# Third sequence's layernorm scalings over steps 28 to 31 and behind the walk, and one copy of z moved from ScalarE to VectorE

**Profile.** The page is one execution under the profiler, slowest core; times in us unless marked ns, Lnnn a source line. Parts: engine busy times, 40 slices in busy tenths (PEclk is TensorE's granted clock), DMA queues, the critical chain, the costliest instruction groups (busy, mean ns, idle before and its releaser), DMA issues.

```text
span 403.5 us, 8254 instructions
## 1 busy us (share of the span) xinstructions
PE 395.2 (98%) x2795; PEld 304.4 (75%) x2795; DVE 303.9 (75%) x1027; ACT 296.3 (73%) x828; POOL 279.9 (69%) x368
## 2 busy tenths in 40 slices
PE   7999989999999999999999999999999999999997
PEld 6788867777777777777778777777777777668886
DVE  4879589989888569899973888788748998554432
ACT  2565699887788678788883889888848878844564
POOL 5266159898999848988985788878837879952000
PEclk9999999999999999999999999999999999999999
DMA  6991000000000000000000000000043000001521
GB/s 202 266 291 52 2 1 2 2 1 2 2 0 2 0 2 2 0 2 2 1 2 2 0 2 0 2 2 0 3 104 106 2 0 2 2 1 37 146 79 54
DMA packets 23171, 13.93 MB, mean 35 GB/s; under 512 B 7069, under 2 KB 20954, under 8 KB 23130
## 3 DMA queue, kind: packets, MB, share of 16 engines
q1 hardware_dynamic: 22832, 13.27, 12.0%
q10 hardware_dynamic: 298, 0.13, 0.1%
HBM read 12.35 MB, written 1.05 MB: 33 GB/s over the span
## 4 chain that ended last, share of the span: by engine, by line
PE 90%; DVE 6%; POOL 2%; issue 0%; ACT 0%; POOLq 0%; DVEq 0%; ACTq 0%
PE bank L1352 17%; PE bank L1336 16%; PE bank L1323 15%; PE bank L1178 7%; PE bank L1091 6%; PE bank L1189 6%; PE bank L1362 5%; PE bank L1092 5%; PE bank L1093 5%; DVE prob L972 3%; PE bank L1205 2%; PE bank L1461 1%; POOL prob L480 1%; PE bank L1164 1%; PE bank L1111 1%; PE bank L1216 1%
## 5 line engine op out<-in xcount | busy, mean ns | idle before, releaser
L480 POOL TENSOR_TENSOR prob<-prob,row_rec 128x384 f32<-128x384 f32 (+3 forms) x256 | 176.1, 721 | 48.2 <-DVE row_rec L979 48.0
L672 ACT ACTIVATE prob<-prob,neg_max 128x128 f32<-128x128 f32 (+3 forms) x256 | 140.2, 549 | 28.7 <-DVE neg_max L972 28.7
L972 DVE CUSTOM_DVE_ANT_0 prob<-bank,mask 128x128 f32<-128x128 f32 (+3 forms) x256 | 109.4, 483 | 26.2 <-PE bank L1323 25.7
L1336 PE MATMUL bank<-ident,prob 128*128 128x128 f32 x640 | 84.8, 273 | 0.4 <-POOL prob L480 0.4
L1336 PEld LDWEIGHTS bank<-ident,prob 128*128 128x128 f32 x640 | 75.0, 141 | 12.4 <-DVE neg_max L972 0.8
L1352 PE MATMUL bank<-probT,v_sb 128*64 128x256 f32 (+3 forms) x512 | 76.0, 439 | 0.0
L988 DVE COPY probT<-bank 128x512 f32<-128x512 f32 (+1 forms) x96 | 56.5, 596 | 21.6 <-PE bank L1336 18.9
L1352 PEld LDWEIGHTS bank<-probT,v_sb 128*64 128x64 f32 x512 | 33.9, 136 | 42.8 <-issue 38.2
L682 ACT COPY probT<-bank 128x512 f32<-128x512 f32 (+1 forms) x96 | 48.1, 512 | 13.2 <-PE bank L1336 11.1
L672 ACT ACTIVATION_READ_ACCUMULATOR prob<-prob,neg_max 128x1 f32 x256 | 47.9, 187 | 0.0
L1323 PE MATMUL bank<-k_hi,q_lo 64*128 64x128 f32 (+3 forms) x256 | 44.9, 345 | 1.0 <-DVE q_lo L902 1.0
(11 more groups left out here) (133 smaller groups left out, 663.3 us busy)
## 6 DMA issues: line engine op xcount, KB each, us to landing
w_sb<-in_L_ffn_w SPq DMA_DIRECT2D x32, 256.0 KB, 4.3
out_x<-x_res SPq DMA_DIRECT2D x7, 128.0 KB, 1.8
x_res<-in_L_attn_resid_stream SPq DMA_DIRECT2D x2, 256.0 KB, 4.7
probT<-in_L_attn_W_q SPq DMA_DIRECT2D x1, 512.0 KB, 7.0
probT<-in_L_attn_W_k SPq DMA_DIRECT2D x1, 512.0 KB, 8.9
probT<-in_L_attn_W_v SPq DMA_DIRECT2D x1, 512.0 KB, 7.0
wo<-in_L_attn_W_o SPq DMA_DIRECT2D x1, 512.0 KB, 6.9
bv_row<-in_L_attn_b_v SPq DMA_DIRECT2D x1, 512.0 KB, 6.3
```

The lines of the kernel that those rows point to most:

```text
L480: pool.tensor_tensor(chunk, chunk, row_rec[:, p % 2, s:s + 1].broadcast_to([P, P * (qi + 1)]), ALU.mult).then_inc(prob_ready, 1)
L672: act.activation(chunk, chunk, ACT.Exp, bias=neg_max[:, p % 2, s:s + 1], scale=-1.0, accum_out=row_sum[:, p % 2, s:s + 1]).then_inc(exp_do ...
L972: dve.tensor_tensor_reduce(prob[:, p % 2, h, Q_AT[qi]:Q_AT[qi] + w], src, mask[:, S - w:S], -SCALE, BIG, ALU.add, ALU.min, neg_max[:, p % ...
L1336: ins = pe.transpose(bank[:, at + (qi - key) * P:at + (qi - key + 1) * P], prob[:, p % 2, h, Q_AT[qi] + key * P:Q_AT[qi] + (key + 1) * P], ...
```

**Old kernel.**

| what | value |
|---|---|
| time, median of 3 | 404.92 us (404.59 to 405.17) |
| the profiled execution: its time, its span | 405.37 us, 403.5 us |
| PE busy | 395.2 us (98%) |
| DVE, ACT, POOL busy | 303.9, 296.3, 279.9 us |
| PE in the chain that ended last | 90% (DVE 6%, POOL 2%) |
| granted TensorE clock, mean | 1.0 of full speed |

**Task.**

```python
x = x + 0.5 * ffn(layernorm(x))      # phase 0: inside ffn a second layernorm, a dense layer, 8 experts, a dense layer
x = x + attn(layernorm(x))           # phase 1: inside attn a second layernorm, q/k/v, causal softmax, z = P v, z W_o
x = x + 0.5 * ffn(layernorm(x))      # phase 2: needs layernorm(x) ("once") and layernorm(layernorm(x)) ("twice")
```

**Patch.** In place of four "once" scalings in step 28 and four "twice" scalings in step 29, DVE makes two "once" scalings in step 28, one in step 29, and the last one together with the first "twice" scaling in step 30. The other three "twice" scalings come behind the walk, after DVE has made the first half of the next block's front (`front_one(1, 0, 0)`). In step 31 the copy of z (pair 29) out of PSUM is made by DVE, ahead of its copy of the first transposes, and not by ACT; ACT's other copies of z stay where they were. A step's norm work is now a list, since step 30 has two entries.

```diff
--- before.py
+++ after.py
@@ -103,18 +103,20 @@
 
         return sum(1 for phase, _ in NORMS[:n] if phase != 1)
 
-    ALL, LOW, HIGH = range(TB), range(TB // 2), range(TB // 2, TB)
+    ALL, LOW, HIGH, LAST = range(TB), range(TB // 2), range(TB // 2, TB), range(TB - 1, TB)
     NORM_STEPS = {}
     for at, phase, b, stages in ((2, 1, 1, ((0, ALL), (2, ALL))),
                                  (5, 1, 3, ((0, ALL), (2, LOW), (2, HIGH))),
                                  (NP + 3, 2, 0, ((0, ALL), (1, LOW), (1, HIGH), (2, LOW), (2, HIGH))),
-                                 (3 * NP + 3, 2, 2, ((0, ALL), (1, ALL), (2, ALL)))):
+                                 (3 * NP + 3, 2, 2, ((0, ALL), (1, LOW), (1, range(2, 3)), (1, LAST)))):
         for i, (stage, tiles) in enumerate(stages):
-            NORM_STEPS[at + i] = (norm_of(phase, b), b, stage, tiles)
+            NORM_STEPS[at + i] = [(norm_of(phase, b), b, stage, tiles)]
+    NORM_STEPS[G - 2].append((norm_of(2, 2), 2, 2, range(1)))
+    TWICE_AT_EXIT = range(1, TB)
 
     def norm_work(g):
 
-        return NORM_STEPS.get(g)
+        return NORM_STEPS.get(g, [])
 
     with ExitStack() as ctx:
         def sb(name, shape, dt=F32):
@@ -519,9 +521,9 @@
                     pool.wait_ge(bo_in, 16)
                 if g in (3, 10, 14, 18):
                     add_bo((3, 10, 14, 18).index(g))
-                norm = norm_work(g)
-                if norm and norm[2] == 0:
-                    rstd(norm[0])
+                for n, _, stage, _ in norm_work(g):
+                    if stage == 0:
+                        rstd(n)
 
             walk(step)
             split_z(B - 1, NP - 2)
@@ -701,8 +703,7 @@
                     if g == 1 and s == 3:
                         qk_high(g * 2 + 3, k_hi, par, C_BK + nxt, K_BANK)
                         qk_high(g * 2 + 4, q_hi, par, C_BQ + nxt, Q_BANK)
-                z_last = G - 3 <= g < G - 1
-                if g >= 2 and not z_last:
+                if 2 <= g < G - 3:
                     evac_z(*before(b, p, 2))
                 if g - 1 in X_STEPS:
                     act.wait_ge(xin_ready, X_STEPS[g - 1] + 1)
@@ -710,7 +711,7 @@
                 if 1 < g < G - 1:
                     qk_high(g * 2 + 3, k_hi, par, C_BK + nxt, K_BANK)
                     qk_high(g * 2 + 4, q_hi, par, C_BQ + nxt, Q_BANK)
-                if z_last:
+                if G - 3 <= g < G - 1:
                     evac_z(*before(b, p, 2))
                 if g >= 1:
                     evac_pt(*before(b, p, 1), 1)
@@ -988,6 +989,13 @@
                 dve.tensor_copy(probT[:, p % 2, h, PT_AT[c]:PT_AT[c] + PT_WIDTH[c]], bank[:, 0:PT_WIDTH[c]]
                                 ).then_inc(pt_evac[0], 1)
 
+            def evac_z(b, p):
+
+                g = b * NP + p
+                dve.wait_ge(pv_done, g + 1)
+                dve.wait_ge(z_split, g - 1)
+                dve.tensor_copy(z_staged(g), ZT[:]).then_inc(z_ready, 1)
+
             def add_out(b):
 
                 dve.wait_ge(out_back, b + 1)
@@ -1018,13 +1026,13 @@
                     evac_side_v(0)
                 if g >= 2 and has_v(g - 1):
                     evac_v(g - 1)
+                if g == G - 1:
+                    evac_z(*before(b, p, 2))
                 if g == 1:
                     evac_pt(*before(b, p, 1), 0)
                     qk_low(g * 2 + 3, k_lo, k_hi, par, C_BK + nxt, K_BANK)
                     qk_low(g * 2 + 4, q_lo, q_hi, par, C_BQ + nxt, Q_BANK)
-                norm = norm_work(g)
-                if norm:
-                    n, nb, stage, tiles = norm
+                for n, nb, stage, tiles in norm_work(g):
                     if stage == 0:
                         if b >= 1:
                             dve.wait_ge(out_added, b)
@@ -1048,6 +1056,7 @@
             walk(step)
             evac_pt(B - 1, NP - 2, 4)
             front_one(1, 0, 0)
+            norm_twice(norm_of(2, 2), 2, TWICE_AT_EXIT)
             evac_pt(B - 1, NP - 1, 0)
             front_one(1, 0, 1)
             evac_pt(B - 1, NP - 1, 2)
```

**Estimate beforehand.** The prediction took TensorE to bound the kernel and summed 0.51 + 0.50 + 0.2 = 1.2 us off 404.92, or 403.7 us. Range 403.0 to 404.6 us; faster 0.75, same 0.20, slower 0.05.

**Outcome.** Run time stayed within half a per cent, down by 0.33%.

The changed kernel takes 403.31 us (403.11 to 403.60, 6 runs) against 404.81 us (404.07 to 405.18, 6 runs) before: 1.50 us less by the medians, a ratio of 0.9967 with a 95% interval of 0.9957 to 0.9977.

What follows compares the result with a forecast made beforehand.

Steps and rivals of the forecast that it cites:

- The two waits in the walk: Before the scores of steps 29 and 30: TensorE's waits for the low half of q go, 0.51 + 0.50 = 1.0 us.
- What was taken out of the two steps: DVE in steps 28 and 29: two and three of four scalings leave, about 0.95 us and about 1.3 us.
- Where the work went: DVE's gaps: two scalings, about 0.9 us, fit 1.42 us in step 30; three, about 1.4 us, fit 3.06 us later.
- The wait behind the walk: TensorE's 0.24 us wait after step 31 needs ACT's copy of the fourth transposes, behind z; about 0.2 us goes.
- DVE's own z copy: Step 31: fits mostly into DVE's waits, delays the reciprocals by under 0.2 us, which TensorE does not see.
- strongest way to a slower kernel: DVE's z copy, near 0.7 us, delays last copies and divisions; freed waits return for ACT's high q; slower 0.05.

**Why the prediction was right, and which of its terms were mis-sized.**

**The cause.** The change gains 1.5 us (403.31 against 404.81 us, ratio 0.9967, interval 0.9957 to 0.9977) because TensorE no longer waits for the low half of q at the end of steps 28 and 29, and, a smaller part, no longer waits for ScalarE behind the walk. With the scalings moved and the z copy left on ScalarE, the stretch from step 28 to the first product with v behind the walk is 1.19 us shorter than before; with the z copy moved alone, 0.27 us; with both, 1.48 us.

**The two waits in the walk.** The prediction took TensorE's waits of 0.51 and 0.50 us before the scores of steps 29 and 30 as what could be gained, since DVE would be ready earlier by more than that. Right in mechanism, and slightly too small: step 28 went from 9.52 to 8.88 us and step 29 from 8.74 to 8.18 us, 0.64 and 0.56 us. The idle time that a trace shows before a matmul is counted from the modelled end of the one before, and without a wait the matmuls overlap: in the changed kernel the transposes of step 28 run from 322.12 to 323.59 us and the scores start at 323.52 us. So a removed wait gave back its idle time and the overlap of some 0.07 us. In step 28 the last transposes also took 1.47 us and not 1.53 us.

**What was taken out of the two steps.** The prediction counted 0.95 us less in step 28 and 1.3 us less in step 29. It was 1.16 us (1.93 to 0.77 us) and 1.24 us (1.76 to 0.52 us). Neither set the time: what was gained is the wait, not the work removed.

**Where the work went.** The prediction said that two scalings fit into DVE's gap of 1.42 us in step 30, and three into one of 3.06 us behind the walk, for 0.9 and 1.4 us. They fit, and step 30 stayed at 8.18 us; but both were dearer than forecast. In step 30 the two took 1.12 us and the gap shrank to 0.37 us, and behind the walk the three took 2.43 us in place of 1.4 us and left 0.42 us. They were done at 350.22 us, 0.66 us before TensorE began the group of transposes that has their tiles. The forecast took the mean price of step 28 (1.93 us for four), where the scalings ran beside GpSimd divisions of 0.41 and 0.62 us; the three behind the walk ran beside longer ones of 1.04 and 0.83 us and a cast of 0.61 us. This term of the prediction was mis-sized by 1.0 us, and that had no consequence only because the gap was wide enough for the true price too. That the gaps are limits was seen with all four second scalings in step 30: a new wait of 0.35 us for the low half of q came before step 31, and the kernel took 403.76 us.

**The wait behind the walk.** The profile put the wait of 0.24 us down to a DVE copy of transposes. The prediction held, by the program, that it was ScalarE's copy of the fourth group of transposes, late because of the z copy ahead of it, and expected 0.2 us. ScalarE's two copies now start 5.71 us into step 31 and not 6.17 us. The first product with v behind the walk came 0.28 us earlier in the changed kernel, 7.76 us into the last stretch in place of 8.04 us. With the scalings moved alone the wait of 0.24 us stayed; with the z copy moved alone it went, and steps 28 and 29 kept their length. In the changed kernel TensorE starts there at 346.97 us while the named DVE copy runs until 347.21 us. The transposes come 0.40 us earlier in the step (7.09 in place of 7.49 us), but 0.12 us of that is lost again: the product with v starts at 347.64 us, behind the end of the transposes (347.57 us), and by the program it needs ScalarE's copy of the sixth group, which ends at 347.54 us. That this copy holds it now was not tested. A profile names as releaser the event that came last; here the semaphore of that copy had reached the wanted value one copy earlier.

**DVE's own z copy.** It was expected to delay the reciprocals by under 0.2 us. They came 5.84 us into step 31 (345.72 less 339.88 us), against 5.83 us before: no delay, since the copy ahead of them ended at 345.70 us, when the last exponentials, for which they wait too, were just done (345.69 us). The prediction's strongest way to a slower kernel (this z copy delays DVE's last transpose copies and GpSimd's last divisions, and the freed waits come back as waits for ScalarE's high half of q) did not come about: DVE's copy of the first transposes starts 5.14 us into step 31 against 5.10 us, GpSimd's divisions end 9.70 us into it in both kernels, and the profile of the changed kernel lists no wait of TensorE between 305 and 362 us.

**What the prediction did not ask.** Whether it was enough to put the scalings elsewhere in the same two steps. It was not: with all eight kept in steps 28 and 29 but behind the low half of q and the last copy, step 28 lost its wait, and the kernel took 409.35 us, 4.5 us more than before: TensorE stood still for 1.73 and 1.76 us before the last scores of steps 29 and 30, and behind the first of these it ran in part at the lower clock, 1.7 us more. DVE's end of a step is as critical as its middle: a copy that opens the next step frees the bank of that step's last scores.

**What to carry to other kernels.**

Where a bound engine waits for a chain on another engine, moving work out of that chain is worth about the wait (here 1.20 us for waits shown as 1.01 us) and not the work moved (2.4 us), and the work lands for free only in a gap of the receiving engine that is wide enough by the price it has there, beside whatever runs then. Before work goes to the end of a step, look for the first thing of the next step that a bound engine wants from the same engine. Where the profile names a releaser, look up in the program which count of the semaphore the wait asks for: here it was the other engine of the two.

**What the runs showed of the hardware that was not expected.**

**The price of one scaling goes with what GpSimd does beside it.** A scaling of 128x128 fp32 in SBUF took 0.33 us at the least and 1.10 us at the most in the changed kernel, and 0.63 to 1.08 us for the four of step 28 when they were put at the end of that step. Behind the walk three took 2.43 us (1.10, 0.86 and 0.63 us) beside two divisions of 1.04 and 0.83 us and a cast of 0.61 us on GpSimd, and further on four took 1.12 us, when GpSimd had nothing to do. In step 28 of the kernel before, the four took 0.42, 0.44, 0.65 and 0.65 us beside divisions of 0.41, 0.41, 0.62 and 0.62 us; in step 29, 0.67 and 0.65 us beside two of 0.61 us, and then 0.34 us twice, beside none. Each scaling with such a partner ended 0.08 to 0.09 us after it. GpSimd's divisions take 0.40, 0.62, 0.83 and 1.04 us for 128, 256, 384 and 512 columns, and GpSimd did not pay: its eight of step 31 took 5.64 us with scalings beside the last of them (these began at 347.79 us, the divisions ended at 349.58 us) and 5.64 us before, with none.

The kernel before, groups of GpSimd's divisions by shape (busy us, mean ns, idle before):

```profile
L480 POOL TENSOR_TENSOR prob<-prob,row_rec 128x512 f32<-128x512 f32 x64 | 66.6, 1041 | 20.4 <-DVE row_rec L979 20.2
L480 POOL TENSOR_TENSOR prob<-prob,row_rec 128x384 f32<-128x384 f32 x64 | 53.0, 827 | 0.0
```

By the Trainium skill, page "SBUF — State Buffer", section "Who interferes with whom", the two engines share a pair of ports, which a DVE instruction of this kind in a two-port mode and a GpSimd instruction hold for their whole length, so that the second to start stands still. The trace agrees in that the dearest scalings, 1.08 and 1.10 us, ran beside the longest divisions, 1.04 us, and ended just after them; that it is this lock, no run here shows by itself.

**The clock after a gap.** With all eight scalings kept in steps 28 and 29 but put at the end of the step TensorE twice stood still for about 1.7 us. Behind the first of these gaps its granted clock fell to 0.63 of full in the mean over 4.65 us, with 0.50, the lower level (1.2 GHz), in the middle of it; behind the second, as long, it stayed at 1.00. Ahead of the first it had been busy without a pause through step 28 (8.88 us) and for 1.66 us of step 29; ahead of the second it had been busy since the end of the first gap. So such a gap may cost its length once, or twice over. By the Trainium skill, page "TensorE: Matmul & The Clock Gate", section "What's actually happening", the clock depends on how busy the engine has been of late. The trace agrees at the first gap, and at the second it shows no fall; why only the first brought the clock down stays open.
